# Attention and depthwise convolution on 8 cores: denominator sums over four key tiles, no additions on VectorE before the last half, and a first half packed head by head

### What does this kernel compute?

```
xn = group_norm(x)                              # 32 groups of 12 channels
q, k, v = qkv_w @ xn                            # 12 heads of 32, 1024 tokens
attn = softmax(q k^T / sqrt(32)) @ v            # for each head
x = x + proj_w @ attn + proj_b
kern[c] = sum over 4 points p of weights[c, p] * tent[p]   # 11x11 for each channel
x = x + depthwise_conv11x11(group_norm(x), kern)
```

### What was edited?

What it does, part by part:

1. `DEN_GROUPS` becomes (4, 4) for eleven halves and (4, 3, 1) for the last. The first step of each sum has no addition. `alone(u)` is true for the last step, a sum of one: its `den` reads `probs` directly.
2. `DVE_HELPS` is empty: VectorE adds in the last half alone. `add_up` gets a second form, a reduction over two places of the ring, for VectorE before the last half; `probsum` becomes a fifth place of `probs`.
3. The first half goes head by head: `FIRST_PACKED` gives the order of (head, token half) for packing and for the maxima; the query blocks' DMAs (three for each head and token half) are issued by SP, the key blocks' three by ScalarE. Each head's maxima are turned, copied and placed by themselves (`heads_done`, `placed`), and the scores and exponentials of the first four steps go head by head (`nth`, `TILES`).
4. The weights come in five parts, v's third; GpSimd's splitting of parts 2 to 4 is planned behind the whole normalisation of image 0, v needs part 2 alone.
5. Planner: other due times for the projections of q, k (`qk_due`) and v, a `NARROW_US` of 1.06 for `pv` and `den`, .0017 us a column for the convolution, 1.33 for the repetition, and image 0's convolution pieces due every 2.1 steps (1.7).

```diff
-DEN_GROUPS = [(8,)] * HALVES
+DEN_GROUPS = [(4, 4)] * (HALVES - 1) + [(4, 3, 1)]
-W_PARTS = ((0, P), (C, C + P), (P, C), (C + P, 3 * C))
+W_PARTS = ((0, P), (C, C + P), (2 * C, 3 * C), (P, C), (C + P, 2 * C))
+def alone(u):
+    return DEN_FIRST[DEN_IN[u]] == DEN_LAST[DEN_IN[u]]
-DVE_HELPS = ((2, 5, 7), (5, 7))
+DVE_HELPS = ((), ())
+HEADS_FIRST = 1
+FIRST_PACKED = ((0, 0), (1, 0), (0, 1), (1, 1), (2, 0), (2, 1), (3, 0), (3, 1))
-def unit(k):
+def unit(a, k):
     half, rest = divmod(k, MAX_UNITS)
-    keys, rest = divmod(rest, MAX_UNITS // QC)
-    j, tile = divmod(rest, MT)
+    n, tile = divmod(rest, MT)
+    j, keys = FIRST_PACKED[n] if a == 0 and half == 0 else divmod(n, QC)
     return j, half * MT + tile, keys
+def heads_done(x, n):
+    if x >= HEADS_FIRST:
+        return slice(0, HG) if n == MAX_UNITS - 1 else None
...
+def placed(x, j):
+    return HG * x + j + 1 if x < HEADS_FIRST else (HG - 1) * HEADS_FIRST + x + 1
+def nth(u, j):
+    x, t = divmod(u, KT)
+    return KT * HG * x + PROB_RING * j + t if x < HEADS_FIRST and t < PROB_RING else HG * u + j
+TILES = sorted(((u, j) for u in range(LAST) for j in range(HG)), key=lambda tile: nth(*tile))
...
-            put("POOL", ("w_rest", i), (2.7, 4.4)[i - W_FIRST], -60, [("split_weights", i), ("rstd", 0, 0)])
+            put("POOL", ("w_rest", i), (2.7, 1.8, 1.8)[i - W_FIRST], -60, [("split_weights", i), ("xn_rest", 0, XN_PARTS - 1)])
-        return {0: -60, 1: -20, 2: 2, 3: 23, 4: 38, 5: 54}[a] + i
+        return {0: -60, 1: -3, 2: 12, 3: 25, 4: 40, 5: 56}[a] + i
+            for j, h in FIRST_PACKED:
+                for queue, to in (("SP", "q"), ("ACT", "k")):
+                    put(queue, ("pack_" + to, j, h), 1.95, qk_due(0, 3) + .1 * j, [("qk_lo", 0, 1 + 2 * h)], lag=LAND)
-            due = -10 + t if b == 0 else 43 + t
+            due = -2 + t if b == 0 else 43 + t
-            due = KT * (x - 1) + (n + 1) / HG - MAX_LEAD if x > 0 else -50
+            due = KT * (x - 1) + (n + 1) / HG - MAX_LEAD
...
-        put("PE", ("pv", u), HG * tile, u + 1.5, after)
+        put("PE", ("pv", u), NARROW_US, u + 1.5, after)
-        after = [("add", last, n) for n in range(ADDS)]
+        after = [("exp", last, HG - 1)] if alone(last) else [("add", last, n) for n in range(ADDS)]
-CONV_FROM, CONV_PACE = 66, 1.7
+CONV_FROM, CONV_PACE = 66, 2.1
-        probs = sb("probs", [P, PROB_RING, HG, QN])
-        probsum = sb("probsum", [P, HG, QN])
+        probs = sb("probs", [P, PROB_RING + 1, HG, QN])
...
+            if n >= by_pool(u) and u < DVE_ADDS_FROM and (first or SUM_HOMES[w] == 0):
+                two = sorted((u % PROB_RING, (u - 1) % PROB_RING if first else PROB_RING))
+                pair = probs[:, two[0]:two[1] + 1:two[1] - two[0], heads, :]
+                e.tensor_reduce(total.rearrange("p j q -> p (j q)"), pair.rearrange("p r j q -> p (j q) r"),
+                                AX.X, ALU.add).then_inc(done, 1)
+                return
+        def pack_first(e, to, j, h):
+            e.wait_ge(lo_ready, 2 * h + 2)
+            tokens = slice(h * QN, (h + 1) * QN)
+            for name, at, part in PLACES:
+                if name == to:
...
+                    e.dma_start(dst.bitcast(F32), src.bitcast(F32)).then_inc(packed_first[h][j], 16)
```

More of the change, by code:

```diff
@@ L86 @@
 SECOND_LAST = max(w for w, home in enumerate(SUM_HOMES) if home == 1)
+def alone(u):
+    return DEN_FIRST[DEN_IN[u]] == DEN_LAST[DEN_IN[u]]
 def sum_free(w):
-    same = [v for v in range(w) if SUM_HOMES[v] == SUM_HOMES[w]]
+    same = [v for v in range(w) if SUM_HOMES[v] == SUM_HOMES[w] and not alone(DEN_FIRST[v])]
     return same[-1] + 1 if same else 0
 DVE_ADDS_FROM = LAST - KT
-DVE_HELPS = ((2, 5, 7), (5, 7))
+DVE_HELPS = ((), ())
 def by_pool(u):
@@ L163 @@
 TILE_US = QN * COLUMN_US
+NARROW_US = 1.06
 POOL_BANKS = 6
@@ L235, in sum_step, with all_packed @@
     def sum_step(u, j):
+        if alone(u):
+            return ("den", DEN_IN[u])
         return ("add", u + (u in DEN_FIRST), j // ADD_HEADS)
+    def all_packed(a, j):
+        if a == 0:
+            return [("pack_" + to, j, h) for to in "qk" for h in range(QC)]
+        return [("pack", a, j)]
     for part in range(CT * 2):
@@ L311, in plan @@
             k = half * MAX_UNITS + n
-            due = KT * (x - 1) + (n + 1) / HG - MAX_LEAD if x > 0 else -50
-            j, _, keys = unit(k)
-            put("PE", ("smax", a, k), tile, due, [("pack", a, j, keys if x == 0 else QC - 1)], opens=("smax", a, k))
-            last = n == MAX_UNITS - 1
-            after = [("smax", a, k)] + ([("max_rows", x - QC)] if last and a > 0 else [])
-            put("DVE", ("max", a, k), .69 + .25 * last, due, after, frees=("smax", a, k))
-        put("PE", ("max_rows", x), .12, due, [("max", a, k)], opens=("max_rows", x))
@@ L319, in plan @@
[L319 to L321 removed]
+            due = KT * (x - 1) + (n + 1) / HG - MAX_LEAD
+            j, _, keys = unit(a, k)
+            if x == 0:
+                after = [("pack_q", j, 0), ("pack_k", j, keys)]
+            else:
+                after = all_packed(a, j)
+            put("PE", ("smax", a, k), tile, due, after, opens=("smax", a, k))
@@ new lines, in plan @@
+            heads = heads_done(x, n)
+            after = [("smax", a, k)]
+            if heads and a > 0:
+                after.append(("max_rows", x - QC, HG - 1))
+            put("DVE", ("max", a, k), .69 + .25 * bool(heads), due, after, frees=("smax", a, k))
+            if heads is None:
+                continue
+            last = heads.stop - 1
+            due -= 2
+            put("PE", ("max_rows", x, last), .12, due, [("max", a, k)], opens=("max_rows", x, last))
+            after = [("max_rows", x, last)]
@@ new lines, in plan @@
+            if placed(x, last) > 1:
+                after.append(("max_dma", x, last - 1) if x < HEADS_FIRST and last > 0 else ("max_dma", x - 1, HG - 1))
+            put("DVE", ("max_copy", x, last), .3, due, after, frees=("max_rows", x, last))
+            put("SP", ("max_dma", x, last), .65, due, [("max_copy", x, last)], lag=LAND)
+    for u, j in TILES:
+        x, t = divmod(u, KT)
+        a = x // QC
+        due = nth(u, j) / HG
+        after = []
+        if t == 0:
+            after = [("max_dma", x, j)] if j in heads_of(x) else [("max_dma", x, HG - 1)] if j == 0 else []
+        put("PE", ("scores", u, j), tile, due, after + all_packed(a, j), opens=("scores", u, j))
+        after = [("scores", u, j)]
+        if u >= PROB_RING:
+            after += [("pv", u - PROB_RING), sum_step(u - PROB_RING, j)]
+        if u == 0:
+            after += [("w_rest", len(W_PARTS) - 1), ("proj_rest",)]
+        put("ACT", ("exp", u, j), .61, due, after, frees=("scores", u, j))
@@ L324, in plan @@
     for u in range(LAST):
-        a, step = divmod(u, STEPS)
         x, t = divmod(u, KT)
         b = x // HALVES_B
-        for j in range(HG):
-            after = [("max_dma", x)] if t == 0 and j == 0 else []
-            put("PE", ("scores", u, j), tile, u + j / HG, after + [("pack", a, j, QC - 1)], opens=("scores", u, j))
-            after = [("scores", u, j)]
-            if u >= PROB_RING:
-                after += [("pv", u - PROB_RING), sum_step(u - PROB_RING, j)]
-            if u == 0:
-                after += [("w_rest", len(W_PARTS) - 1), ("proj_rest",)]
-            put("ACT", ("exp", u, j), .61, u + j / HG, after, frees=("scores", u, j))
@@ L636, in wait_packed @@
             if a == 0:
-                e.wait_ge(packed_first[j], PACKED)
-            e.wait_ge(packed[j], PACKED * (a + 1))
+                for h in range(QC):
+                    e.wait_ge(packed_first[h][j], PACKED)
+            else:
+                e.wait_ge(packed[j], PACKED * a)
         def wait_summed(e, u, j):
+            if alone(u):
+                e.wait_ge(den_done, DEN_IN[u] + 1)
+                return
             u += u in DEN_FIRST
@@ L882, in den @@
                 x, last = DEN_LAST[w] // KT, DEN_LAST[w]
-                for n in range(ADDS):
-                    wait_summed(pe, last, ADD_HEADS * n)
+                if alone(last):
+                    pe.wait_ge(exp_done, nth(last, HG - 1) + 1)
+                    summed = probs[:, last % PROB_RING]
+                else:
+                    for n in range(ADDS):
+                        wait_summed(pe, last, ADD_HEADS * n)
+                    summed = sums[SUM_HOMES[w]]
                 if DEN_FIRST[w] % KT == 0 and w > 0:
```

177 lines of the change are left out of this document (92 added, 85 removed).

### What did one profiled run look like?

The page is one execution under the profiler, slowest core; times in us unless marked ns, Lnnn a source line. Parts: engine busy times, 40 slices in busy tenths (PEclk is TensorE's granted clock), DMA queues, the critical chain, the costliest instruction groups (busy, mean ns, idle before and its releaser), DMA issues.

```text
span 587.1 us, 8372 instructions; the slowest of 8 cores (573.8 to 587.1 us)
## 1 busy us (share of the span) xinstructions
PE 532.2 (91%) x2710; PEld 338.3 (58%) x2710; DVE 447.4 (76%) x662; ACT 322.6 (55%) x538; POOL 367.4 (63%) x172
## 2 busy tenths in 40 slices
PE   0679999959998995999999999999899999997997
PEld 0556955424455452556765654446565665676997
DVE  3768888888868889777766876887979768984554
ACT  1602355847654752566466377956576688415860
POOL 4420068788859794889849938978898991410000
PEclk9988999969998996999999998999999999997999
DMA  8391540010810055100063030450000001000000
GB/s 222 108 224 50 120 96 2 3 53 18 182 37 1 21 125 145 73 2 19 1 138 97 3 109 19 101 133 17 19 34 6 20 18 38 2 18 19 37 37 36
DMA packets 20673, 35.26 MB, mean 60 GB/s; under 512 B 6488, under 2 KB 8984, under 8 KB 20632
## 3 DMA queue, kind: packets, MB, share of 16 engines
q1 hardware_dynamic: 19192, 32.99, 21.3%
q10 hardware_dynamic: 1440, 1.74, 1.4%
HBM read 12.42 MB, written 3.24 MB: 27 GB/s over the span
## 4 chain that ended last, share of the span: by engine, by line
PE 69%; issue 10%; DVE 8%; POOL 6%; ACT 3%; DMA 3%; SPq 1%; POOLq 0%; ACTq 0%; DVEq 0%
PE bank L845 14%; PE acc_o L876 12%; PE bank L864 12%; PE bank L928 10%; PE bank L832 7%; PE bank L817 4%; PE bank L913 4%; POOL probsum L666 4%; PE bank L947 3%; DVE probsum L666 3%; PE acc_d L888 2%; POOL y_first L666 2%; DVE halfmax L1272 2%; DMA y_first<-in_x 2%; DVE y_first L666 1%
## 5 line engine op out<-in xcount | busy, mean ns | idle before, releaser
L1272 DVE TENSOR_REDUCE halfmax<-bank 128x1 f32<-128x512 f32 x384 | 244.9, 682 | 68.3 <-PE bank L845 67.2
L1056 ACT ACTIVATE probs<-bank 128x512 f32<-128x512 f32 x384 | 210.3, 602 | 107.8 <-PE bank L864 103.1
L666 POOL TENSOR_TENSOR probsum<-probsum,probs 128x1024 f32<-128x1024 f32 x86 | 211.7, 2483 | 20.7 <-ACT probs L1056 14.9
L845 PE MATMUL bank<-kp,qp 96*128 96x512 f32 x384 | 161.0, 438 | 16.6 <-DVE halfmax L1272 10.4
L864 PE MATMUL bank<-qp,kp 97*128 97x512 f32 x384 | 154.6, 421 | 1.5 <-DVE y_second L1311 0.5
L845 PEld LDWEIGHTS bank<-kp,qp 96*128 96x128 f32 x384 | 73.8, 195 | 91.8 <-issue 76.3
L876 PE MATMUL acc_o<-probs,v 128*32 128x512 f32 x768 | 104.9, 619 | 0.1
L864 PEld LDWEIGHTS bank<-qp,kp 97*128 97x128 f32 x384 | 72.9, 193 | 44.2 <-ACT probs L1056 12.1
L666 POOL TENSOR_TENSOR probsum<-probs 128x1024 f32<-128x1024 f32 x18 | 42.5, 2380 | 63.9 <-ACT probs L1056 55.6
L928 PE MATMUL bank<-tent,stage_q 128*128 128x196 f32 (+5 forms) x384 | 76.3, 339 | 0.1
L928 PEld LDWEIGHTS bank<-tent,stage_q 128*128 128x128 f32 x384 | 65.9, 194 | 7.8 <-issue 2.5
(11 more groups left out here) (93 smaller groups left out, 480.1 us busy)
## 6 DMA issues: line engine op xcount, KB each, us to landing
qp<-stage_q SPq DMA_DIRECT2D x60, 128.0 KB, 2.4
kp<-stage_k SPq DMA_DIRECT2D x60, 128.0 KB, 2.4
y_first<-in_x SPq DMA_DIRECT2D x6, 512.0 KB, 6.7
rden<-den_small SPq DMA_DIRECT2D x11, 256.0 KB
attn<-in_x SPq DMA_DIRECT2D x4, 512.0 KB, 4.3
y_second<-in_x SPq DMA_DIRECT2D x3, 512.0 KB, 4.6
probs<-in_wqkv SPq DMA_DIRECT2D x1, 960.0 KB, 12.0
out_y<-y_first SPq DMA_DIRECT2D x3, 272.0 KB, 2.1
```

Of the source, the lines that this page charges most:

```text
L666: e.tensor_tensor(total, before, probs[:, u % PROB_RING, heads, :], ALU.add).then_inc(done, 1)
L845: pe.matmul(ps[:], qp[0:3 * D, s, t // MT, j, t % MT * P:(t % MT + 1) * P], kp[0:3 * D, s, j, keys * QN:(keys + 1) * QN], start=True, stop ...
L1056: act.activation(probs[:, u % PROB_RING, j, :], banks[BANK["scores", u, j]][:], ACT.Exp, scale=SCALE).then_inc(exp_done, 1)
L1272: dve.tensor_reduce(halfmax[:, half, col, keys:keys + 1], banks[BANK["smax", a, k]][:], AX.X, ALU.max).then_inc(smax_read, 1)
```

### How fast was the old version?

| | us |
|---|---|
| median of 3 runs | 589.31 (585.98 to 590.05) |
| the profiled execution: its time | 589.34 |
| its span on the slowest core (core 5) | 587.1 |
| spans of the eight cores | 573.8 to 587.1 |
| busy on core 5: PE, DVE, POOL, ACT | 532.2, 447.4, 367.4, 322.6 |
| the twelve halves on core 5 | 70.5 to some 516 |
| last convolution on core 5 | 533 to 587 |

### What did the forecast say?

TensorE's matmul work was taken as the bound, plus its holes and half clock, with GpSimd second. Terms -6 +1 -14 +2 +2 +2 -3 = -16 from 587.1 gave 571.1, with 2.2 around it 573 us; range 558 to 589.

### Faster or slower?

The edit saved 3.4% of the run time.

The changed kernel is faster. The ratio of its runs to those of the kernel before is 0.966 (95% interval 0.960 to 0.972); times 589.68 us, the median of before measured beside it, that is 569.5 us, against a forecast of 573.

The account below looks back on a forecast made before the run.

Parts of the forecast that it names:

- start: Up to the first value product, which could come 9 us earlier: 1.55 to 9.6 us gained, taken as -6.
- middle, halves 2 to 5: 104.7 to 254.3 us: VectorE's collisions with GpSimd go; -17.5 to -12.6 us, taken as -14, near GpSimd's 92% share.
- 254.3 to 339.8: This stretch has no loss to win; added denominator products cost +2.0 us.
- 339.8 to 479.3: Products +4.0, idle time and clock -3, GpSimd's waits for denominator products +1: sum +2 us.
- last half: Two more products, +2.0 us; the chain gets shorter by under 1 us, which convolution covers.
- tail: Three convolution pieces remain for the hole from 533.5 to 545 us; 0 to -6 us, taken as -3.
- Products: Denominator groups of 8 key tiles become 4 and 4: 13 more products on TensorE, +13.0 us in all.
- TensorE's view: 104.7 to 254.3 us, by TensorE: idle time -15.3, half clock -6.2, products +4.0, so -17.5 us.
- A: TensorE fills everything: start -9, middle -17.5, second image +1, tail -6, rest +5; 563 us, chance 0.18.
- B: GpSimd late above about 92% of a half, TensorE stands at the mid-half product; +8, 597 us, chance 0.12.
- C: Gains only pay the products: start -2, middle -9, tail 0, products +9 in other stages; 587 us, chance 0.15.
- D: Collisions stay, as something other than additions with two SBUF inputs holds VectorE; nothing won, chance 0.01.

Follow-up runs that it names:

- e2_whole_maxima: Changed kernel with the first half's maxima, row of maxima and scores for all four heads at once; 0.968 of the kernel before, 567.88 us.
- e1_tent_early: Changed kernel with the nine VectorE instructions for the tent (convolution) weights due at -9 instead of 6; 0.957 of the kernel before, 562.51 us.
- e2_pace_17: Changed kernel with the first image's convolution pieces due every 1.7 steps, not 2.1; 0.975 of the kernel before, 572.38 us.
- e2_help_only: Kernel before with VectorE's additions outside the last half given to GpSimd, sums still over eight tiles; 1.029 of the kernel before, 604.39 us.

### Why was the prediction right, and where not?

The time, the sign and the range held: 573 us forecast, 569.5 measured, in 558 to 589. That the sum came within 3 us is in good part luck: its stages missed by 1.4 to 6.8 us, in both directions. By stage, forecast and measured (core 5 before, core 0 after):

| stage | forecast | measured |
|---|---|---|
| to the second half (start -6, first half +1) | -5 | 104.7 to 103.7: -1.0 |
| middle, halves 2 to 5 | -14 | 149.6 to 128.8: -20.8 |
| 254.3 to 339.8 | +2 | 85.5 to 88.9: +3.4 |
| 339.8 to 479.3 | +2 | 139.5 to 136.8: -2.7 |
| last half | +2 | 33.6 to 34.1: +0.5 |
| tail | -3 | 74.2 to 75.7: +1.5 |
| sum | -16 | -19.1 |

*Products: right.* 25 groups of 1.0 us.

*Start: wrong.* The prediction set its own test, the first value product before 69 us and wrong after 72; it came at 73.09. Its parts came: the shift in 0.16 us, products for maxima 4.4 us earlier. Two things failed. The 5.5 us taken "because only one head's row, scores and exponentials are then left" were not there: TensorE's fixed order has projections of v, the next maxima and four score tiles of each earlier head in front of that product, and it stood 11.2 us after the copy of the last row of maxima, where it had been 8.1 on core 5 before. With all heads at once it comes 5 us earlier (e2_whole_maxima). And "so GpSimd starts on their additions early" was booked as a lead alone, with no look at what VectorE still had to do after them: e1_tent_early gives the price, 5.9 us. The hole at 93 us is also an idle time above 3 us that a maximum ends, of which the prediction wanted none. The same collision was in the text two paragraphs higher, and its victims were looked for among the additions only. A step that an engine starts earlier has to be laid over everything that the other engine has queued there.

*Middle: right in its mechanism, too small.* The idle time of TensorE fell by 16.4 us, from 18.2 to 1.8, where the term has 15.3. Its busy time fell by 4.4 although four products of 1.0 came in, so the clock gave 8.4 us, where the term has 6.2. The two stretches of the earlier trace rows left out the end of the first slow stretch, and what follows the third hole: the clock is 0.66 from 179.7 to 184.7, with 4.40 of 5.0 us busy. That is 3.3 us more than the -17.5 of TensorE's view. The other 3.5 lie in the choice of -14, which held back for GpSimd. But GpSimd was not held at 126 us of work: at the share of 92% that the text takes from the half from 446.4 it has 117.95 us of 128.8, 91.6%. The share was right, the work not, with 58 instructions for the 61 I counted and 2.39 us an addition for 2.48. Part of the 20.8 is core 5's own; on the median core the stage gives 17.1.

*340 to 480, last half and tail: right in sum, booked in the wrong place.* Forecast +1, measured -0.7. The change of pace was worth 4.0 us (e2_pace_17) where I took 3 for it, but its gain appears in halves 8 to 12, where 28 convolution products fewer stand than in e2_pace_17, and the tail takes them up in its holes, with a clock of 0.98 for 0.95. GpSimd's wait for the denominator product, taken at +1, came twice as often, as expected, but for 1.5 times as long in all, 12.6 us in six waits of at most 2.7 for 8.3 in three, and TensorE was busy 135.68 of 136.8 us beside it.

*Rivals.* A's middle came true and its start did not. B did not occur, with GpSimd at 91.6% in the middle. e2_help_only shows how near a bound by GpSimd is: with two additions more a half, and sums over eight, the kernel is slower than before by 2.9%. C's start (-2) was the better guess of the start. D is excluded for the middle, where the additions alone bring 14.0 us; but at the start the nine instructions of the tent, none of them an addition of probabilities, did hold VectorE.

### What carries over to other kernels?

Before an engine's work is moved earlier, list what the engine that it collides with has queued in that place, down to operations of 18 columns: here one due time, that of nine small instructions, was worth 5.9 us. Compare two orders only with such a collision out of both: the head-by-head start looked neutral with the late chain (0.966 and 0.968), and was a loss of 0.7% with the early one. GpSimd stood near 92% busy here, and moving VectorE's additions onto it paid only with two a half taken off it in the same step; each half of that edit alone was a loss or nothing (2.9% and 0.3%). And when the metric is the slowest core, a part's worth is also the spread that it takes away: two parts with 8 and 5 us on the slowest core gave 19 together.

### What was not expected of the hardware?

VectorE's wait beside GpSimd is not small where its own instruction is: 0.15 us became 3.87 for 128x18. Nor does it always end with the GpSimd instruction that it met: this one lasted past a seam, to the end of the unbroken run (85.36 us for VectorE's 85.40), while others got in at a seam. A large read by tensor_reduce beside the same kind of run took 2.26 to 2.38 us in all 22 cases on each of the eight cores.
